# A gated cross-attention and expert block: GpSimd divides the attention outputs, and the statistics of four batches are taken before the first maximum

### What does this kernel compute?

```python
# x, ctx: (16, 128, 512); 8 heads; queries and keys both keep 512 positions
def xattn(q, k, v):                     # q = layernorm(x), k = v = ctx, per batch
    qh = q.reshape(b * 8, 16, 512); kh = k.reshape(b * 8, 16, 512); vh = v.reshape(b * 8, 16, 512)
    qk = einsum('bdm,bdn->bmn', qh, kh) / sqrt(16)
    return einsum('bmn,bcn->bcm', softmax(qk, axis=-1), vh)
x = x + tanh(g_xattn) * xattn(layernorm(x), ctx, ctx)
y = layernorm(x)
# 16 experts, top 4 per token, plus one shared expert with a sigmoid gate
x = x + tanh(g_ffn) * (moe(y) + sigmoid(y @ w_eg) * shared(y))
```

### Which lines change?

VectorE no longer divides in slots 1 to 29. It copies the turned outputs with their sums (128x272) into one of two SBUF tiles (`take`), and GpSimd raises the sums to the power -1 and multiplies (`normalise` on GpSimd). Groups 29 to 31 are still divided by VectorE. The rows of batches 2 to 5 are loaded to places of their own at the start, and VectorE takes their statistics before its first maximum instead of in the slots.

```diff
--- before.py
+++ after.py
@@ -208,6 +208,8 @@
         o_sb = sb("o_sb", [P, D])
         recip = sb("recip", [P, KC, HG, 1])
         attn_t = sb("attn_t", [P, KC, TOK])
+        with_sums = [sb(f"with_sums{i}", [P, KC, HG, HD + 1]) for i in range(2)]
+        minus_one = sb("minus_one", [P, KC, HG, 1])
         x_res = [sb(f"x_res{i}", [P, D]) for i in range(2)]
         yn = sb("yn", [P, D])
         yn32 = sb("yn32", [P, KC, TOK])
@@ -215,6 +217,8 @@
         g_raw = sb("g_raw", [P, 2])
         bn = sb("bn", [P, 2, 6])
         mean_var = [sb(f"mean_var{i}", [P, 2]) for i in range(2)]
+        bn_ahead = sb("bn_ahead", [P, 4, 6])
+        mean_var_ahead = sb("mean_var_ahead", [P, 4, 2])
         back = sb("back", [P, D])
         var_eps = sb("var_eps", [P, 1])
         eps = sb("eps", [P, 1])
@@ -228,6 +232,8 @@
 
 
         x_in, k_in = ([y_all[:, b * D:(b + 1) * D] for b in (B - n, B - n + 1)] for n in (2, 4))
+        AHEAD = range(2, 6)
+        x_ahead = {b: y_all[:, (B - 10 + b) * D:(B - 9 + b) * D] for b in AHEAD}
         ex = Experts(sem, yn_t, (ws_gate, ws_up, ws_down), (w_gate, w_up, w_down),
                      w_raw=w_raw, w_split=w_split,
                      g_ps=[score_ps[:, i, 0, :] for i in range(2)], u_ps=[score_ps[:, i, 1, :] for i in range(2)])
@@ -244,6 +250,7 @@
         o_cleared = sem("o_cleared")
         fixed_rows = [sem(f"fixed_rows{i}") for i in range(4)]
         x_loaded = [sem(f"x_loaded{i}") for i in range(2)]
+        ahead_loaded = sem("ahead_loaded")
         k_loaded = [sem(f"k_loaded{i}") for i in range(2)]
         k_stored = [sem(f"k_stored{i}") for i in range(2)]
         q_stored = [sem(f"q_stored{i}") for i in range(2)]
@@ -266,7 +273,8 @@
         exp_done = sem("exp_done")
         pv_done = sem("pv_done")
         o_done = sem("o_done")
-        ot_done, rc_done, norm_done = sem("ot_done"), sem("rc_done"), sem("norm_done")
+        ot_done, rc_done, norm_done, taken = sem("ot_done"), sem("rc_done"), sem("norm_done"), sem("taken")
+        minus_one_set, inverse_done = sem("minus_one_set"), sem("inverse_done")
         back_done, scaled_done, y_done = sem("back_done"), sem("scaled_done"), sem("y_done")
         bn2_done, mv2_done, ve2_done, rstd2_done, yn_done = (sem(n) for n in ("bn2_done", "mv2_done", "ve2_done", "rstd2_done", "yn_done"))
         nm_done, nm2_done = sem("nm_done"), sem("nm2_done")
@@ -376,7 +384,8 @@
                 if waits:
                     sp.wait_ge(xn_done, b - 1)
                     sp.wait_ge(k_lo_done, b - 1)
-                sp.dma_start(x_in[j], x[b]).then_inc(x_loaded[j], 16)
+                if not (isinstance(b, int) and b in AHEAD):
+                    sp.dma_start(x_in[j], x[b]).then_inc(x_loaded[j], 16)
                 sp.dma_start(k_in[j], ctx_in[b]).then_inc(k_loaded[j], 16)
 
             def store_halves(b, j, heads=slice(0, HEADS), k_stored=k_stored, q_stored=q_stored):
@@ -411,6 +420,8 @@
 
             for b in range(2):
                 load_rows(b, b, False)
+            for b in AHEAD:
+                sp.dma_start(x_ahead[b], x[b]).then_inc(ahead_loaded, 16)
 
             store_halves(0, 0, slice(0, HG), k_first, q_first)
             sp.wait_ge(fixed_rows[0], 1)
@@ -481,14 +492,18 @@
                 pool.wait_ge(k_hi_done, b + 1)
                 pool.tensor_tensor(k_lo[j], k_in[j], k_hi[j].bitcast(F32), ALU.subtract).then_inc(k_lo_done, 1)
 
+            def moments(b, j):
+
+                return mean_var_ahead[:, b - 2, :] if isinstance(b, int) and b in AHEAD else mean_var[j][:, :]
+
             def deviation(b, j):
                 pool.wait_ge(mv_done, b + 1)
-                pool.tensor_tensor(var_eps[:, :], mean_var[j][:, 1:2], eps[:, :], ALU.add).then_inc(ve_done, 1)
+                pool.tensor_tensor(var_eps[:, :], moments(b, j)[:, 1:2], eps[:, :], ALU.add).then_inc(ve_done, 1)
                 pool.wait_ge(ve_done, b + 1)
                 pool.tensor_tensor(rstd[j][:, :], var_eps[:, :], expo[:, :], ALU.pow).then_inc(rstd_done, 1)
 
             def negative_mean(b, j):
-                pool.tensor_scalar(neg_mean[j][:, :], mean_var[j][:, 0:1], -1.0, 1.0, ALU.mult, ALU.mult).then_inc(nm_done, 1)
+                pool.tensor_scalar(neg_mean[j][:, :], moments(b, j)[:, 0:1], -1.0, 1.0, ALU.mult, ALU.mult).then_inc(nm_done, 1)
 
             def prepare(b, j, n, s):
 
@@ -501,12 +516,15 @@
                 pool.sem_inc(pool_waited, 1)
                 pool.tensor_copy(k_hi[j], k_in[j]).then_inc(k_hi_done, 1)
                 lower_keys(b, j)
+                if s.at_least(1):
+                    normalise(s)
                 deviation(b, j)
                 negative_mean(b, j)
                 pool.wait_ge(rstd_done, b + 1)
                 pool.wait_ge(nm_done, b - 1)
                 pool.sem_inc(pool_waited, 1)
-                pool.tensor_scalar(xn[j][:, :], x_in[j], neg_mean[j][:, 0:1], rstd[j][:, 0:1],
+                rows = x_ahead[b] if isinstance(b, int) and b in AHEAD else x_in[j]
+                pool.tensor_scalar(xn[j][:, :], rows, neg_mean[j][:, 0:1], rstd[j][:, 0:1],
                                    ALU.add, ALU.mult).then_inc(xn_done, 1)
                 if has_back(s):
                     residual_of(s)
@@ -578,6 +596,22 @@
                 pool.wait_ge(mhi_done, g + 1)
                 pool.tensor_tensor(lo, whole_max, hi, ALU.subtract).then_inc(mlo_done, 1)
 
+            def normalise(s):
+
+                q, g, b = (s.q - 1) % 4, s.g - 1, 2 * s.r + (s.q + 1) // 2 - 1
+                both = with_sums[q % 2]
+                if isinstance(g, int) and g == 0:
+                    pool.wait_ge(minus_one_set, 1)
+                pool.wait_ge(taken, g + 1)
+                pool.tensor_tensor(recip[:, :, :, :], both[:, :, :, HD:HD + 1], minus_one[:, :, :, :], ALU.pow).then_inc(inverse_done, 1)
+                if q % 2 == 0 and not (isinstance(g, int) and g == 0):
+                    pool.wait_ge(back_done, b)
+                dst = attn_t[:, :, (q % 2) * GR:(q % 2 + 1) * GR].rearrange("p k (h e) -> p k h e", h=HG)
+                pool.wait_ge(inverse_done, g + 1)
+                pool.sem_inc(pool_waited, 1)
+                pool.tensor_tensor(dst, both[:, :, :, 0:HD], recip[:, :, :, :].to_broadcast([P, KC, HG, HD]),
+                                   ALU.mult).then_inc(norm_done, 1)
+
             def residual(b, j, n):
 
                 pool.wait_ge(scaled_done, b + 1)
@@ -598,10 +632,14 @@
                 if prepared(s):
                     prepare(2 * s.r + 2 + s.q // 2, s.q // 2, s.r + 1, s)
                 elif has_back(s):
+                    if s.before(NG - 2):
+                        normalise(s)
                     residual_of(s)
                 if has_late(s):
                     reciprocal_deviation(batch_late(s))
                     normed(batch_late(s), 1 if s.q == 1 else 0)
+                if s.q % 2 == 1 and s.at_least(1) and s.before(NG - 2):
+                    normalise(s)
                 if s.known() and s.g >= NG - 3 and s.g < NG - 1:
                     lower_weights(2 * (s.g - NG + 3))
 
@@ -717,7 +755,7 @@
         def _(dve):
             def statistics(j, n):
 
-                dve.wait_ge(x_loaded[j], 16 * n + 16)
+                dve.wait_ge(x_loaded[j], 16 if isinstance(n, int) and n == 0 else 16 * n - 16)
                 dve.bn_stats(bn[:, j, :], x_in[j]).then_inc(bn_done, 1)
 
             def first_variance(b, j):
@@ -742,14 +780,24 @@
                 dve.tensor_reduce(maxima[q % 2][:, :].rearrange("p (h u) -> p u h", u=8)[:, u, :], sa_ps[:, pair_of_unit(q, g, u), :, :],
                                   AX_X, ALU.max).then_inc(max_done, 1)
 
+            def take(q, g, bank):
+
+                dve.wait_ge(ot_done, g + 1)
+                if not (isinstance(g, int) and g < 2):
+                    dve.wait_ge(norm_done, g - 1)
+                dve.sem_inc(dve_waited, 1)
+                dve.tensor_copy(with_sums[q % 2][:, :, :, :],
+                                bank.rearrange("p (k h e) -> p k h e", k=KC, h=HG)[:, :, :, 0:HD + 1]).then_inc(taken, 1)
+
             def normalise(q, g, b, bank):
 
                 view = bank.rearrange("p (k h e) -> p k h e", k=KC, h=HG)
                 dve.wait_ge(ot_done, g + 1)
+                dve.wait_ge(norm_done, g)
                 dve.reciprocal(recip[:, :, :, :], view[:, :, :, HD:HD + 1]).then_inc(rc_done, 1)
                 if q % 2 == 0 and not (isinstance(g, int) and g == 0):
                     dve.wait_ge(back_done, b)
-                dve.wait_ge(rc_done, g + 1)
+                dve.wait_ge(rc_done, g - (NG - 4))
                 dst = attn_t[:, :, (q % 2) * GR:(q % 2 + 1) * GR].rearrange("p k (h e) -> p k h e", h=HG)
                 dve.tensor_tensor(dst, view[:, :, :, 0:HD], recip[:, :, :, :].to_broadcast([P, KC, HG, HD]),
                                   ALU.mult).then_inc(norm_done, 1)
@@ -773,14 +821,14 @@
                 if s.known() and g == 0:
```

(26 more changed lines are left out.)

### What does the profiler show before the change?

One profiled execution on the slowest core, in us unless ns is written; L12 is line 12 of the kernel. 1 busy time (PEld: TensorE's weight loads), 2 busy tenths in 40 slices (PEclk: granted clock), 3 DMA queues, 4 the chain that ended last, 5 costly groups with the idle time before them and its releaser, 6 DMA issues.

```text
span 1123.4 us, 21490 instructions
## 1 busy us (share of the span) xinstructions
PE 1094.6 (97%) x5718; PEld 738.5 (66%) x5719; DVE 811.1 (72%) x1164; ACT 529.0 (47%) x1055; POOL 569.3 (51%) x624
## 2 busy tenths in 40 slices
PE   2999999999999999999999999999999999999998
PEld 1344444444444448887888878888888888878887
DVE  5799999999999329753443566666666666649887
ACT  1588888888888731111111144444444444421110
POOL 3235544554453313057668257665845756148762
PEclk9999999999999999999999999999999999999999
DMA  8667777777776029934564166667675676433665
GB/s 225 170 182 211 219 222 207 202 236 202 212 202 187 30 77 405 375 139 165 200 222 169 66 197 216 195 182 228 183 223 180 188 222 180 139 105 104 181 195 185
DMA packets 138864, 214.34 MB, mean 191 GB/s; under 512 B 16192, under 2 KB 61760, under 8 KB 138816
## 3 DMA queue, kind: packets, MB, share of 16 engines
q1 hardware_dynamic: 108062, 131.11, 39.5%
q0 software_dynamic: 18016, 61.88, 17.6%
q10 hardware_dynamic: 12738, 20.76, 5.5%
HBM read 117.48 MB, written 91.75 MB: 186 GB/s over the span
## 4 chain that ended last, share of the span: by engine, by line
PE 63%; DVE 0%; ACT 0%; issue 0%
PE score_ps L144 21%; PE score_ps L1763 19%; PE d_ps L1789 10%; PE d_ps L1720 8%; PE o_ps L1720 3%; PE d_ps L1777 1%; PE o_ps L1777 1%; PE o_ps L1672 0%; PE o_ps L1675 0%; DVE y_all L1526 0%; PE score_ps L1684 0%; DVE th L1618 0%; PE o_ps L1692 0%; DVE hid L1623 0%; PE o_ps L1691 0%; ACT th L1379 0%
## 5 line engine op out<-in xcount | busy, mean ns | idle before, releaser
L742 DVE TENSOR_REDUCE maxima<-score_ps 128x2 f32<-128x1024 f32 x256 | 302.4, 1216 | 25.9 <-PE score_ps L856 25.7
L689 ACT ACTIVATE probs<-sb_ps 128x512 f32<-128x512 f32 x512 | 270.3, 595 | 54.8 <-PE sb_ps L883 54.5
L144 PE MATMUL score_ps<-yn_t,w_split 128*128 128x512 f32 x1056 | 254.7, 398 | 0.0
L1763 PE MATMUL score_ps<-w_split,x_split 128*128 x948 | 246.9, 398 | 0.0
L144 PEld LDWEIGHTS score_ps<-yn_t,w_split 128*128 128x128 f32 x1056 | 197.1, 188 | 51.8 <-issue 5.6
L1763 PEld LDWEIGHTS score_ps<-w_split,x_split 128*128 128x128 f32 x948 | 172.2, 188 | 32.5
L856 PE MATMUL score_ps<-places,q_stack 48*128 48x512 f32 x512 | 167.4, 482 | 22.4 <-DMA q_stack<-q_dram 17.3
L883 PE MATMUL sb_ps<-q_stack,places 50*128 50x512 f32 x512 | 172.8, 444 | 0.8 <-ACT probs L689 0.7
L1221 POOL CAST w_split<-w_raw 128x1024 fp32r<-128x1024 f32 x63 | 66.9, 1062 | 180.5 <-POOLq L1321 107.3
L1226 POOL TENSOR_TENSOR w_split<-w_raw,w_split 128x1024 fp32r<-128x1024 f32 x63 | 153.3, 2433 | 4.1
L894 PE MATMUL o_ps<-probs,v_t 128*17 128x512 f32 x1024 | 137.4, 609 | 0.0
(11 more groups left out here) (158 smaller groups left out, 1181.8 us busy)
## 6 DMA issues: line engine op xcount, KB each, us to landing
xs_dram<-zero SPq DMA_DIRECT2D x1, 20224.0 KB, 58.7
res_dram<-stage ACTq DMA_DIRECT2D x79, 256.0 KB, 2.5
places<-k_dram SPq DMA_DIRECT2D x64, 192.0 KB, 3.5
q_stack<-q_dram SPq DMA_DIRECT2D x64, 192.0 KB, 4.0
stage<-xs_dram SPq DMA_DIRECT2D x160, 64.0 KB, 2.3
h_split<-xs_dram SPq DMA_DIRECT2D x156, 64.0 KB, 2.3
w_raw<-in_L_ffn_w_gate_dram POOLq DMA_DIRECT2D x16, 512.0 KB, 4.4
w_raw<-in_L_ffn_w_up_dram POOLq DMA_DIRECT2D x16, 512.0 KB, 6.8
```

The costliest lines, as they stand in the source:

```text
L144: mm = pe.matmul(dst[i], w[:, k, f * P:(f + 1) * P], self.yn_t[:, b, k, t * self.SPAN:(t + 1) * self.SPAN], start=(k == 0 and n == 0), sto ...
L689: act.activation(probs_of(s.q, c)[:, head(j)[2], :], sb_ps[:, bank_of_score(s, e), :], ACT.Exp, scale=SCALE).then_inc(exp_done, 1)
L742: dve.tensor_reduce(maxima[q % 2][:, :].rearrange("p (h u) -> p u h", u=8)[:, u, :], sa_ps[:, pair_of_unit(q, g, u), :, :], AX_X, ALU.max) ...
L1763: mm = pe.matmul(gu_ps[j], x_split[j][:, b, k, :], w_split[:, bass.ds(at + (a * 3 * ex.PIECE + k * 2 * FE), 2 * FE)], start=(n == 0), stop ...
```

### How fast was the old version?

| what | value |
|---|---|
| time, median of 3 runs | 1124.58 us (1124.49 to 1125.31) |
| the profiled execution's own time, and its span | 1125.15 us, 1123.4 us |
| 0 to 28 us: busy PE, DVE, ACT, POOL | 7.43, 16.64, 3.90, 8.50 us; DMA share 0.88 |
| 196 to 252 us (five slots): busy PE, DVE, ACT, POOL | 56.00, 53.07, 49.52, 28.97 us |
| 196 to 252 us: granted TensorE clock | 1.00 |
| from 28 to 380 us: TensorE's weight loads waiting for maxima, for exponentials | 60.8 us, 53.5 us |
| from 28 to 380 us: VectorE waiting for scores | 21.0 us |

### Did it help?

Slower: a run takes 6.4% more time than it did.

| | before | after |
|---|---|---|
| time, median of 4 runs | 1124.73 us | 1195.88 us (1194.53 to 1197.37) |
| ratio | | 1.0638, 95% interval 1.0623 to 1.0652 |
| profiled execution's own time, its span | 1125.15, 1123.4 us | 1196.34, 1194.6 us |
| start of the first and of the last maximum | 18.16, 374.3 us | 18.49, 445.5 us |
| granted TensorE clock, mean of the span | 1.00 | 0.96 |

The kernel became 71 us slower, and all of it lies in attention: from the first maximum to the last 356.1 us became 427.0 us (+70.9), while from there to the end both kernels take 749.1 us.

What follows compares the result with a forecast made beforehand. VectorE, 95% busy, was taken to bound attention, ScalarE (88%) close behind. Savings of 8 and 3.4 us at 80% gave -9, turning back +5, the start +1: about -3 us, 1122 us, between 1114 and 1140.

Steps and rivals of the forecast that it cites:

- The power at 1.2 us: GpSimd's added power of -1 on 16 columns, put at 1.2 us; one column costs 0.55 us.
- The rival forecast: GpSimd's power grows 0.36 us per column to 5.8 us; TensorE waits 3 to 4 us more; about 1165 us; slower: 0.35.
- TensorE waits about 1 us, 0.5 us of it lost: Turning back in every second slot: 0.5 us lost in each of 14, 7 us gross, idle time covering 2, +5 net.
- VectorE bounds the slot, so 0.29 us less in 29 slots is worth 8 us at full value: Attention slots: a copy of about 0.40 us replaces VectorE's 0.69 us division, 8 us before the 80% discount.
- The statistics' 3.4 us: Four bn_stats with aggregations leave the slots for VectorE's 4.67 us idle before the first maximum, saving 3.4 us before the discount.
- The first score 1 us later: At the start, 1 MB of early loads in front of the first stores delays the first score about 1 us.
- The multiplication at 0.7 us: GpSimd's multiply after the power, put at 0.7 us, in a new chain of about 2.1 us.

### Why was the prediction wrong?

The time was forecast at 1122 us, range 1114 to 1140; it is 1196. The main cause is GpSimd's power of -1, which takes 2.91 us on 16 columns and stands, every second slot, directly in front of the turning back for which TensorE waits. With the power replaced by a multiplication of 0.23 us, attention was 1.7 us longer than before instead of 70.9. That kernel took 1128.2 us, ratio 1.0029 (1.0015 to 1.0043): even with a cheap operation the saving that was forecast did not come, so that step failed by itself.

- **The power at 1.2 us: the step that failed first.** It measured 2.91 us, the reciprocal that it replaces 0.25 us. One column costs 0.55 us, so (2.91 - 0.55) / 15 = 0.16 us went for each further column on average. The forecast had only the row of one column and chose a small price. The rival forecast took the right form, a cost that grows with the columns, with 0.36 us a column; that makes 5.8 us, twice what was measured, and still it gave only 1165 us, as it too had no clock in its sum and counted on the saving on VectorE.
- **TensorE waits about 1 us, 0.5 us of it lost.** From the copy's start to the turning back it takes 4.27 instead of 1.43 us, and TensorE waits 38.8 us in 14 even slots, 2.77 us each. Nothing hid the wait: with the clock held up by filler work the two slots took 2.8 us more than before.
- **The clock: not in the sum at all.** TensorE's clock was granted at 0.50 for some 5 us behind each wait. With 16 useless turns in the wait, the clock stayed at 1.00 and the kernel took 1164.4 us: 2.3 us in each of 14 pairs of slots, nearly half of the loss, are the clock's, 2.8 us the wait's. 14 x (2.3 + 2.8) = 71 us.
- **VectorE bounds the slot, so 0.29 us less in 29 slots is worth 8 us at full value.** Its size was nearly right (0.69 - 0.43 = 0.26 us), its worth was not. With the division handed over in the odd slots alone, where nobody waits for GpSimd, the kernel took 1124.6 us, ratio 1.0010 (0.9999 to 1.0021), and its attention 354.5 us, the same as with all divisions left on VectorE and only the statistics moved. The next maximum started 0.69 us after the copy as it had after the reciprocal, since it waits for scores that TensorE starts only after the maximum in front of the division; they took 0.50 us. VectorE's 95% was a busy share, and the division sat in a gap that stays. Two further reciprocals at that place, on the other hand, cost 7 us, and three small turns on TensorE 9.5 us. So neither engine bounds the slot alone. What would shorten it was not tested.
- **The statistics' 3.4 us.** They fit the idle time in front of the first maximum, as said (3.52 us of it were left in the changed kernel). By themselves they brought nothing in the time: 1125.2 us, ratio 1.0009 (1.0000 to 1.0019), though attention was 1.6 us shorter.
- **The first score 1 us later.** It was 0.3 us later in the changed kernel and 0.6 us with the statistics alone. That is no more than chance can do: with an unchanged start the first maximum began at 16.88 us in one kernel and at 18.16 and 18.22 in two others.
- **The multiplication at 0.7 us** measured 0.62, near enough. The Trainium skill, "GPSIMD Engine Reference", section 4.1, "Engine selection", would leave elementwise work to VectorE because GpSimd is about twice as slow with two inputs. For this multiplication the trace is milder, 0.620 against 0.424 us, or 1.5 times; for the inverse (a power here, a reciprocal there) it is 2.912 against 0.25 us, or 12 times.

### What carries over to other kernels?

Before work goes to another engine, price each operation there at its real width: a price for one column says nothing of 16. Follow the result to who waits for it: the same slow division was free where a slot lay between it and its reader, and cost 5.1 us where the reader stood next. And don't turn a busy share into a gain: look whether the next instruction on the relieved engine would find its input earlier. Here it would not: 0.26 us less work became 0.26 us of waiting.

### What did the hardware show that was not expected?

A wait of 2.7 us on TensorE cost 2.3 us on top, as the clock was granted at 0.50 from about a microsecond into the wait until some 5 us behind it. Sixteen turns of a constant tile, 1.97 us long and placed in the wait, kept it at 1.00 and won 31.5 us (1195.9 to 1164.4). They left 0.8 us of the wait empty.

On GpSimd the price hangs on the operation: over the same 16 columns a multiplication took 0.23 us and a power 2.91 us.
